# Top-2 mixture of experts on one Trainium2 core: which operand of the up products is stationary, and a deeper ring of row buffers

## What was changed

The up products swap operands. Before, the turned tokens were stationary (128x128) and 512 weight columns moved: 12 matmuls a block. Now 128x128 pieces of the weights are stationary and the 128 tokens move: 48 matmuls a block, and their result has the MLP units on the partitions already, so that the four float32 transposes, their semaphore and their PSUM buffer go; ScalarE and VectorE read `inter` from SBUF. TensorE now turns the next block's rows between the w0 and the w1 product. VectorE's order becomes: copy of the next block's turned rows, gate product, low part, weighing of block j-1. The rings `blk` and `ys` have six buffers in place of four, and the loops are unrolled by six.

```diff
--- before.py
+++ after.py
@@ -148,7 +148,7 @@
         def cut(words):
             at[0] += words
             return room[:, at[0] - words:at[0]]
-        SL = 4
+        SL = 6
         blk = [cut(ROW) for _ in range(SL)]
         sil = [cut(MLP) for _ in range(2)]
         inter = [cut(MLP) for _ in range(2)]
@@ -182,7 +182,6 @@
         pH0 = [bank[0][:, :], bank[2][:, :]]
         pH1 = [bank[1][:, :], bank[3][:, :]]
         pXB = bank[4][:, 0:KT * P].bitcast(f16).rearrange("p (k t) -> p k t", t=P)
-        pIT = bank[5][:, :]
         pY = [bank[6][:, 0:E], bank[7][:, 0:E]]
 
 
@@ -269,7 +268,6 @@
         s_H1 = sem("s_H1")
         s_sil = sem("s_sil")
         s_inter = sem("s_inter")
-        s_IT = sem("s_IT")
         s_ih = sem("s_ih")
         s_il = sem("s_il")
         s_Y = sem("s_Y")
@@ -594,8 +592,8 @@
             def step(j, par):
                 act.wait_ge(s_H0, j + 1)
                 a.activation(sil[par], pH0[par], ACT.Silu, scale=1.0 / (XW * WW)).then_inc(s_sil, 1)
-                act.wait_ge(s_IT, j + 1)
-                a.activation(ih[par].rearrange("p k t -> p (k t)"), pIT, ACT.Copy).then_inc(s_ih, 1)
+                act.wait_ge(s_inter, j + 1)
+                a.activation(ih[par].rearrange("p k t -> p (k t)"), inter[par], ACT.Copy).then_inc(s_ih, 1)
             step(0, 0)
             with act.Fori(0, (BLOCKS - 3) // SL) as k:
                 for r in range(SL):
@@ -838,19 +836,17 @@
 
             def step(j, slot, head, tail):
                 par = slot % 2
-
+                if not tail:
+                    rows_turned(j + 1, 1 - par)
                 dve.wait_ge(s_sil, j + 1)
                 dve.wait_ge(s_H1, j + 1)
                 v.scalar_tensor_tensor(inter[par], pH1[par], IW / (XW * WW), sil[par], ALU.mult, ALU.mult)\
                  .then_inc(s_inter, 1)
-                if not tail:
-                    rows_turned(j + 1, 1 - par)
+                dve.wait_ge(s_ih, j + 1)
+                v.tensor_tensor(il[par].rearrange("p k t -> p (k t)"), inter[par], ih[par].rearrange("p k t -> p (k t)"),
+                                ALU.subtract).then_inc(s_il, 1)
                 if not head:
                     weigh(j - 1, (slot - 1) % SL)
-                dve.wait_ge(s_ih, j + 1)
-                dve.wait_ge(s_IT, j + 1)
-                v.tensor_tensor(il[par].rearrange("p k t -> p (k t)"), pIT, ih[par].rearrange("p k t -> p (k t)"),
-                                ALU.subtract).then_inc(s_il, 1)
 
             def weigh(j, slot):
 
@@ -1039,20 +1035,18 @@
                         n += 1
                 mm.then_inc(done, 1)
 
-            def up(j, slot, e):
+            def up(slot, e, c, dst, done):
+
                 par = slot % 2
-                pe.wait_ge(s_xb, j + 1)
-                for c, dst, done in ((0, pH0[par], s_H0), (1, pH1[par], s_H1)):
-                    three(dst, [(xb[par][:, k, :], xb[par][:, KT + k, :],
-                                 weights_of(w_hi, e, c * CH + k * MLP, MLP), weights_of(w_lo, e, c * CH + k * MLP, MLP))
-                                for k in range(KT)], done)
-
-            def turn_inter(j, slot):
-                par = slot % 2
-                pe.wait_ge(s_inter, j + 1)
-                for k in range(MT):
-                    mm = m.transpose(pIT[:, k * P:(k + 1) * P], inter[par][:, k * P:(k + 1) * P], ident[:])
-                mm.then_inc(s_IT, 1)
+                for m_ in range(MT):
+                    n = 0
+                    for k in range(KT):
+                        at_ = c * CH + k * MLP + m_ * P
+                        wh, wl = weights_of(w_hi, e, at_, P), weights_of(w_lo, e, at_, P)
+                        for lhs, rhs in ((wh, xb[par][:, k, :]), (wh, xb[par][:, KT + k, :]), (wl, xb[par][:, k, :])):
+                            mm = m.matmul(dst[:, m_ * P:(m_ + 1) * P], lhs, rhs, start=(n == 0), stop=(n == 3 * KT - 1))
+                            n += 1
+                mm.then_inc(done, 1)
 
             def down(j, slot, e):
                 par = slot % 2
@@ -1065,14 +1059,14 @@
 
             def step(j, slot, uses, e_last, e, ahead, head=False):
 
-                up(j, slot, e)
+                pe.wait_ge(s_xb, j + 1)
+                up(slot, e, 0, pH0[slot % 2], s_H0)
                 if uses is not None:
                     turn_rows(j + 1, (slot + 1) % SL, uses)
+                up(slot, e, 1, pH1[slot % 2], s_H1)
                 if not head:
                     down(j - 1, (slot - 1) % SL, expert_of(j - 1) if e_last is None else e_last)
-                e_next = expert_of(j + 1) if ahead else None
-                turn_inter(j, slot)
-                return e_next
+                return expert_of(j + 1) if ahead else None
             pe.wait_ge(s_table, 1)
             pe.wait_ge(s_wlo, NCH * EXPERTS)
             turn_rows(0, 0, 1)
```

## The computation

```python
x = x + attention(layernorm(x))
z = layernorm(x)
gate_logits = jnp.einsum('bsd,de->bse', z, gate_kernel)
top_k_weights, top_k_indices = jax.lax.top_k(gate_logits, 2)
combine = ...                     # softmax of the two logits, spread over 8 experts
h0 = jnp.einsum('bsd,edm->bsem', z, w0_kernel)      # d = 256, m = 512
h1 = jnp.einsum('bsd,edm->bsem', z, w1_kernel)
inter = jax.nn.silu(h0) * h1
x = x + jnp.einsum('bse,bsem,emd->bsd', combine, inter, wo_kernel)
```

## Where the time went without the edit

| what | us |
|---|---|
| median of 3 runs | 411.85 (408.3 to 412.38) |
| span of the profiled execution (no time of its own is recorded beside the three runs: 412.38, 411.85, 408.3) | 411.1 |
| TensorE busy | 335.2 (82% of the span), x2001 matmuls |
| VectorE, ScalarE, GpSimd busy | 207.7, 135.7, 135.9 |
| up and down matmuls (L1038), high weights and low weights | 157.5 and 102.1 |
| float32 transposes of the gated product (L1054) | 24.4, x156 |
| chain that ended last, by engine | TensorE 54%, DMA 19%, issue 8%, VectorE 7%, GpSimd 5% |
| first and last indirect add of a block to `out` | start at 207.79 and 402.94 |
| one indirect add, issue to landing, median | 3.8 |
| one row load, issue to landing, median | 2.1 |

### Profiler output for the unedited kernel

The page is one execution under the profiler, slowest core; times in us unless marked ns, Lnnn a source line. Parts: engine busy times, 40 slices in busy tenths (PEclk is TensorE's granted clock), DMA queues, the critical chain, the costliest instruction groups (busy, mean ns, idle before and its releaser), DMA issues.

```text
span 411.1 us, 7033 instructions
## 1 busy us (share of the span) xinstructions
PE 335.2 (82%) x2001; PEld 224.0 (54%) x2002; DVE 207.7 (51%) x564; ACT 135.7 (33%) x270; POOL 135.9 (33%) x184
## 2 busy tenths in 40 slices
PE   0899999999997687500899989999999999999970
PEld 0566767788785555400455556555556555556550
DVE  2456767676776778560244444444444444444430
ACT  1346666665565363110122222222222222222210
POOL 3710221321336354773033233333333333333331
PEclk9999999999998655555899999999999999999996
DMA  5752444224005172262123332333232323232311
GB/s 179 252 184 89 155 144 151 67 64 133 23 5 178 20 229 75 87 218 95 27 41 53 51 55 46 58 48 58 45 60 44 60 44 56 48 55 51 59 22 23
DMA packets 28896, 34.44 MB, mean 84 GB/s; under 512 B 3456, under 2 KB 23696, under 8 KB 28880
## 3 DMA queue, kind: packets, MB, share of 16 engines
q1 hardware_dynamic: 20096, 23.05, 18.5%
q0 software_dynamic: 7392, 9.85, 14.2%
q10 hardware_dynamic: 1392, 1.34, 1.0%
HBM read 21.17 MB, written 13.05 MB: 83 GB/s over the span
## 4 chain that ended last, share of the span: by engine, by line
PE 54%; DMA 19%; issue 8%; DVE 7%; POOL 5%; ACT 2%; SPq 2%; POOLq 1%; DVEq 0%; ACTq 0%
PE bank L1038 22%; PE bank L885 12%; DMA out<-room 10%; DMA room<-sent 6%; PE bank L992 5%; POOL sent L451 4%; PE bank L878 3%; PE bank L1054 2%; PE bank L883 2%; PE bank L907 2%; PE bank L1029 2%; DMA sent<-rows,slots_i 2%; DMA room<-in_L_attn_x 1%; DVE room L859 1%; SPq L376 1%
## 5 line engine op out<-in xcount | busy, mean ns | idle before, releaser
L1038 PE MATMUL bank<-w_hi,room 128*128 x624 | 157.5, 328 | 10.3 <-issue 8.2
L495 POOL DMA_INDIRECT out<-room x39 | 60.5, 1550 | 154.0 <-DVE room L859 148.0
L1038 PE MATMUL bank<-w_lo,room 128*128 x312 | 102.1, 327 | 0.0
L1038 PEld LDWEIGHTS bank<-w_hi,room 128*128 128x128 f16 x624 | 61.2, 98 | 49.8 <-issue 15.6
L598 ACT ACTIVATE room<-bank 128x512 f16<-128x512 f32 x39 | 23.3, 597 | 122.2 <-PE bank L1054 122.2
L844 DVE SCALAR_TENSOR_TENSOR room<-bank,room 128x512 f32<-128x512 f32 x39 | 27.0, 692 | 59.3 <-PE bank L1038 59.3
L596 ACT ACTIVATE room<-bank 128x512 f32<-128x512 f32 x39 | 23.3, 597 | 53.0 <-PE bank L1038 53.0
L885 PE MATMUL bank<-wcat,xT 128*128 128x256 f32 x128 | 40.0, 439 | 0.0
L1038 PEld LDWEIGHTS bank<-w_lo,room 128*128 128x128 f16 x312 | 30.5, 98 | 15.8 <-issue 0.6
L852 DVE TENSOR_TENSOR room<-bank,room 128x512 f16<-128x512 f32 x39 | 27.0, 691 | 24.1 <-ACT room L598 24.1
L859 DVE TENSOR_SCALAR room<-bank,room 128x256 f32<-128x256 f32 x39 | 18.8, 483 | 35.5 <-PE bank L1038 35.5
(11 more groups left out here) (149 smaller groups left out, 418.7 us busy)
## 6 DMA issues: line engine op xcount, KB each, us to landing
stage<-in_L_ffn_w_kernel SPq DMA_DIRECT2D x16, 512.0 KB, 3.8
room<-sent SPq DMA_DIRECT2D x39, 136.0 KB, 2.1
stage<-in_L_ffn_wo_kernel SPq DMA_DIRECT2D x8, 512.0 KB, 4.6
room<-in_L_attn_x SPq DMA_DIRECT2D x4, 512.0 KB, 7.1
out<-x SPq DMA_DIRECT2D x16, 128.0 KB, 3.9
sent<-padrows SPq DMA_DIRECT2D x5, 136.0 KB, 3.0
out<-room POOLq DMA_INDIRECT x39, 3.8
sent<-padrows ACTq DMA_DIRECT2D x4, 136.0 KB, 2.8
```

The costliest lines, as they stand in the source:

```text
L495: g.indirect_dma_start(out, bass.IndirectOffsetOnAxis(blk[slot][:, TOK:TOK + 1].bitcast(i32), 0), ys[slot], None, compute_op=ALU.add).then ...
L1038: mm = m.matmul(dst, l, r, start=(n == 0), stop=(n == last))
```

## Forecast, written ahead of the run

A ring of add, load, down and up product bounded the kernel before; afterwards the chain of adds would: 206.2 + 38 x 4.53 = 378.3, plus 8.2 gives a 386.5 us span, 388 with some disturbance, range 384 to 400.

## On the chip

Change in run time: +8.4%.

The kernel became slower: 444.19 us (443.58 to 445.28, 4 runs) against 411.34 of the kernel before, a ratio of 1.084 with a 95% interval of 1.078 to 1.090. The profiled execution took 444.16 us, its span is 441.9. The forecast was 388, in a range of 384 to 400.

The account below looks back on a forecast made before the run.

Parts of the forecast that it names:

- What bounds the kernel before: Second stage: a ring of waits, add to load (2.15 us), down (1.31) and up product (2.59), sets 5.14 us a block.
- The floor of the adds at 4.5 us a block: Second stage: each add waits until the one before has landed, 4.50 us apart; taken as 4.53 a block.
- the sum: Second stage and end: first add at 206.2, 38 blocks of 4.53 us, 8.2 behind them: span 386.5, time said 388.
- The 8.2 us behind the last add: End of the kernel: the stretch behind the last add was to stay at 8.2 us.
- The start of the adds: Start of the second stage: first add about 1.6 us earlier, at 206.2, since block 0 loses its transposes.
- The failed step: Up products: 48 matmuls at 0.055 us, weight loads hidden as in the row turning, 2.64 us a block, about as before.
- A second term: TensorE in the second stage: pauses at the loop's head bring a block from 4.17 to some 4.35 us.
- The strongest way to slower: Up products: 96 instructions a block not issued at that rate, 0.1 us a pair, about 455 us; chance of slower 0.10.

## Review

### Why the prediction was wrong

The main cause of the 444.19 us is the computing of weight addresses on TensorE's own instruction stream. With the same matmuls and weight loads but fixed addresses the kernel took 385.55 us, and with register addresses that are computed once a product 390.9; the blocks took 4.56 and 4.57 us there, 5.94 with all addresses computed.

- **What bounds the kernel before: right.** The forecast read a ring of add, load and down and up product as what sets 5.14 us a block. With six buffers in place of four and nothing else changed the kernel took 390.55 us, a ratio of 0.949, and in the chain of waits read over the loop no load was left.
- **The floor of the adds at 4.5 us a block: right, but never reached.** With fixed addresses the adds stood 4.56 us apart, each waiting for the one before to land, where the sum had 4.53. The 8.2 us behind the last add held too: 8.1.
- **The start of the adds: a smaller miss.** The first add was to come 1.6 us earlier, since block 0 loses its transposes. From the first turning of the rows to the first add it took 13.1 us before, 14.6 in the changed kernel, and still 13.1 with fixed addresses and 13.5 with one address a product; why the lost transposes gave nothing there stays open. That the kernel with fixed addresses came near the 388 of the sum, at 385.55, is in part luck: its second stage began at 188.98 us, where that of the changed kernel began at 193.61, and that has nothing to do with the addresses.
- **The failed step: 48 matmuls at 0.055 us each, "about as before".** The 0.055 was read from the turning of the rows, said to have "this very shape". It has the shape in the array, 128 columns and a weight load each, but not in the stream: its line has no address instruction in the trace, while that of the up product has two for each new weight piece, 1,248 in all. Three matmuls with their two address instructions took 0.235 us, 0.078 each; by the starts in the trace the next weight load comes 0.095 us behind one of these instructions and 0.060 behind the other. A block's up products took 1.88 + 1.80 = 3.68 us in place of 2.64.
- **Why the kernel before didn't show it.** It had the same two address instructions for three matmuls, but three matmuls of 512 columns take 0.65 us and three of 256 take 0.33 (in its trace 0.216 and 0.109 from start to start), and a stream that needs 0.235 hides under either: with six buffers alone TensorE went through its 4.56 us a block without a wait, and the address instruction of the next up product started at 265.88, 0.53 us in front of that product's first weight load. Three of 128 columns take 0.17 (fixed addresses), and it shows. That the stream and not the array was the limit is shown by the run in which each matmul of the up products moved 64 columns in place of 128, with all addresses computed: where its granted clock was 1.00, four blocks took 22.99 us for 23.00.
- **A second term that the forecast had too small.** It allowed 4.35 - 4.17 = 0.18 us a block for pauses. In the changed kernel the first address instruction of each of 37 up products starts 0.10 us in front of the first weight load, so the stream is not ahead of the array there: reading the next expert's number and computing the first address lie open: 0.50 us from the end of the down product to the next up product in each block, and more in two of six blocks, (35.80 - 6 x 5.71) / 6 = 0.26 us on the average. TensorE's records have the reading, 0.30 us long, and 0.83 us in most blocks from its start to the next block's first weight load. The same reading stands in the stream of the kernel with one address a product, and there the next up product followed without a pause, except some 0.4 us at the loop's head: in four of six blocks the first address instruction starts 0.33 to 0.39 us in front of its weight load, the stream is ahead of the array again.
- **The sum again.** 3.68 + 0.22 + 1.31 + 0.50 = 5.71 us a block, 5.97 with the loop's head, instead of 4.53; the adds stood 5.94 apart. With this measured pace the 38 blocks are 38 x (5.94 - 4.53) = 53.6 us longer than forecast, and the first add came 2.1 us later (208.26 for 206.2): 386.5 + 53.6 + 2.1 = 442.2, against a span of 441.9.
- **The strongest way to slower was named, but for another reason.** It said that the 96 matmuls and weight loads of a block might not be issued at that rate, and gave 0.1 us a pair and 455 us, with a chance of 0.10 for slower. That 455 lies near the 444.19 is luck in part: it had the up products too dear (4.8 us for 3.68) and no pauses (0.5 us and more). And it counted matmuls and weight loads alone, which the stream carries in 0.03 us a pair; what it couldn't carry at that pace were the 32 address instructions (0.235 us for three pairs with two of them), which no row of busy work shows.
- **The two parts of the change don't add up simply.** Six buffers alone took 21.5 us off (412.05 to 390.55). The new products with four buffers added 41.9 (to 453.94), some of that, by the chain of waits, through VectorE's later weighing, which put the add (3.72 us) and the load (2.08) back into the chain. Together they added 32.9 (411.34 to 444.19).

The paces of the pairs side by side: at fixed addresses 0.056 us over 24 matmuls with a weight load each, at a granted clock of 1.00; in the changed kernel 0.078 at the same clock. The difference went when the address instructions went. The trace of the changed kernel also shows the stream ahead of the array in one place: behind the turning of the rows, which has no address instructions, the first two threes took 0.17 and 0.18 us (starts at 257.07, 257.24 and 257.42), and only the later ones 0.23 and more.

What stays open: why the next weight load starts 95 or 60 ns behind the start of an address instruction of 46 or 32 ns, why block 0 gained nothing from its lost transposes, and what the later weighing by itself costs.

### What to carry to other kernels

Before cutting matmuls into smaller ones, count all that stands in TensorE's stream for each, the address instructions of operands that depend on a register too: here they are in no busy row of the page, and show there only as "issue" (26.0 us for the weight loads of the up product) and as a larger count of instructions (10,368 for 7,033). A pace read from one group was not that of another whose addresses are made in another way, 0.055 us for the turning and 0.078 for the up product; a cost of 0.235 us for three was hidden under 256 and 512 columns (0.33 and 0.65 us) and bare under 128 (0.17). And where a change has two parts, price each: the six buffers alone would have given 390.55 us, and even products without any address instructions brought the blocks only from 4.61 to 4.56 us, since the chain of adds holds at 4.5 us a block.

### What the runs showed of the hardware that was not expected

- TensorE's next weight load started 0.095 us behind the start of an address instruction for a piece of the high weights and 0.060 us behind that of one for the low weights, about three times and twice a whole pair of weight load and 64-column matmul at fixed addresses (0.03 us), and more than a pair with 128 columns takes there (0.056 us).
- A weight load whose address lies in a register was no slower than one at a fixed address: 0.17 us for three pairs in both.
- Reading a number from SBUF into a register of TensorE (0.30 us) opened no pause while the stream was ahead of the array (one address a product: the next up product started 0.11 us behind the start of the last down matmul in most blocks), and a pause of 0.50 us a block, 0.9 at the loop's head, once it wasn't.
